# Pair attention over 2048 rows of 40 fields: weighted sums split between VectorE and ScalarE, window extension by GpSimd-issued transfers, shift 20 per eight steps, two folded pairs a round

## The diff under test

- Weighted sums of rounds 0 to 14: VectorE no longer sums (four multiply-and-sum instructions a round); it multiplies weights and Gram entries of both duos in two instructions (`weight_round`), and ScalarE sums 390 values per duo in `add_weighted`, two instructions a round. The last round keeps the old form.
- The extension of chunks 3 and on (20 fields behind the 40) is a transfer from SBUF to SBUF, issued by GpSimd, and no VectorE copy. The transpose of those chunks is issued four steps earlier.
- Shift 20 is one VectorE instruction per chunk, in place of one per four steps, once groups are of four steps.
- Two pairs of steps a round (steps 14, 15 and 20, 21) are folded in place of one (16, 17); each is scored 7 steps after its first. No plain score stands behind steps 12 and 14 of a round (before: 13). The ring of `hidden` has 8 tiles in place of 6.

```diff
@@ -50,7 +50,7 @@
     SINGLE_STEPS = 4
     PAIR_STEPS = 32
 
-    RING = 6
+    RING = 8
     INNER_RING = 16
     XT_RING = 3
     SCALED_RING = 2
@@ -108,7 +108,7 @@
         hidden = [sb(f"hidden{s}", [P, STEP]) for s in range(RING)]
         logits = sb("logits", [P, PAIRS])
         weight = sb("weight", [P, PAIRS])
-        weighted = sb("weighted", [P, HALF])
+        weighted = sb("weighted", [P, PAIRS])
         exp_bias = sb("exp_bias", [P, STEP_DUOS])
 
 
@@ -154,6 +154,7 @@
         slots_filled = sem("slots_filled")
         slots_emptied = sem("slots_emptied")
         xt_ready = sem("xt_ready")
+        rest_copied = [sem(f"rest_copied{s}") for s in range(2)]
         scaled_ready = sem("scaled_ready")
         gram_stored = [sem(f"gram_stored{s}") for s in range(2)]
         gram_loaded = sem("gram_loaded")
@@ -169,6 +170,9 @@
         bias_ready = sem("bias_ready")
         exp_done = sem("exp_done")
         sums_done = sem("sums_done")
+        round_weighted = sem("round_weighted")
+        sums_added = sem("sums_added")
+        stats_cleared = sem("stats_cleared")
         down_ready = sem("down_ready")
         scale_ready = sem("scale_ready")
         exp_scaled = sem("exp_scaled")
@@ -190,7 +194,8 @@
         inner_counts = {}
         made = 0
         for first, steps in group_at.items():
-            extra = 1 if steps > 1 or first % 2 == 0 else 0
+            whole_chunk = steps == CHUNK_STEPS // 2
+            extra = 1 if (first % CHUNK_STEPS == 0 if whole_chunk else steps > 1 or first % 2 == 0) else 0
             for s in range(first, first + steps):
                 inner_counts[s, 0] = made + 1 + extra
                 inner_counts[s, 1] = made + 2 + extra
@@ -200,13 +205,13 @@
             return inner_counts[s, half]
 
 
-        FOLD_AT = [16]
+        FOLD_AT = [14, 20]
         FOLD_ROUND = 1
         FOLD_ADD_AT = 8
-        FOLD_SCORE_AT = 5
+        FOLD_SCORE_AT = 7
         folded = [r * ROUND_STEPS + at for r in range(FOLD_ROUND, ROUNDS) for at in FOLD_AT]
         fold_of = {t + part: (t, part) for t in folded for part in range(2)}
-        SCORE_GAPS = (13,)
+        SCORE_GAPS = (12, 14)
         plain = [s for s in range(STEPS) if s not in fold_of]
         scores_between, scores_behind, scored = {}, {}, []
         for s in range(STEPS + 1):
@@ -228,14 +233,15 @@
             return sum(s < r * ROUND_STEPS for s in scored)
 
 
-        TURN_AT = -6
+        TURN_AT = -10
+        COPY_FROM = 3
         SPREAD_AT = -2
         GRAM_AT = -3
 
         gram_after = {n * CHUNK_STEPS + GRAM_AT: n for n in range(2, CHUNKS)}
         gram_after.update({3: 0, 7: 1})
-        turn_after = {n * CHUNK_STEPS + TURN_AT: n for n in range(2, CHUNKS)}
-        turn_after[4] = 1
+        turn_after = {n * CHUNK_STEPS + TURN_AT: n for n in range(COPY_FROM, CHUNKS)}
+        turn_after.update({4: 1, 10: 2})
         spread_after = {n * CHUNK_STEPS + SPREAD_AT: n for n in range(1, CHUNKS)}
 
 
@@ -255,10 +261,10 @@
 
 
         MAX_AT = 7
-        SUMS = 2 * STEP_DUOS
         MEND_AT = -4
         EXP_AT = [4, 5]
-        SUMS_AT = [13, 14]
+        WEIGHTED_AT = 13
+        ADDED_AT = [18, 19]
 
         x_chunks = x.rearrange("(h c b) f e -> h c (b f) e", h=2, b=CHUNK_DUOS)
         y_dram = y.rearrange("(a r k) o -> r a (k o)", a=2, k=ROUND_DUOS)
@@ -302,7 +308,7 @@
                 for parity in range(2):
                     sp.wait_ge(gram_stored[parity], 16 * GRAM_STORES * CHUNKS_PER_ROUND // 2 * (r + 1))
                 if r:
-                    sp.wait_ge(sums_done, SUMS * r)
+                    sp.wait_ge(round_weighted, 2 * r)
                 for j in range(STEP_DUOS):
                     sp.dma_start(gram[:, j * SPAN * FIELDS:(j + 1) * SPAN * FIELDS],
                                  gram_dram[r, j].rearrange("h a k i n -> (h a k) (i n)")).then_inc(gram_loaded, 16)
@@ -379,6 +385,7 @@
             pool.wait_ge(w1_ready, 2)
             nc.gpsimd.tensor_tensor(w1_sized[:, :], w1_turned[:, :], size[:, :], ALU.mult).then_inc(windows_ready, 1)
             pool.wait_ge(windows_ready, 1)
+            nc.gpsimd.memset(stats[:, 3 * STEP_DUOS:4 * STEP_DUOS, :], 0.0).then_inc(stats_cleared, 1)
             nc.gpsimd.memset(sign_window[:, :], 0.0).then_inc(windows_ready, 1)
             pool.wait_ge(columns_ready, 1)
             for quadrant in range(P // QUAD):
@@ -387,6 +394,11 @@
                 at = QUAD - 1 + quadrant % 2
                 nc.gpsimd.tensor_copy(sign_window[rows, at:at + 1], columns[rows, 3 * QUAD:3 * QUAD + 1]).then_inc(
                     windows_ready, 1)
+
+            for n in range(COPY_FROM, CHUNKS):
+                pool.wait_ge(x_turned, n + 2)
+                whole = xt[n % XT_RING][:, :].rearrange("p (d f) -> p d f", f=EXT)
+                pool.dma_start(whole[:, :, FIELDS:EXT], whole[:, :, 0:SPAN]).then_inc(rest_copied[n % 2], 16)
 
         @block.tensor
         def _(pe):
@@ -563,6 +575,11 @@
                                      bias=exp_bias[:, j:j + 1],
                                      accum_out=stats[:, STEP_DUOS + j, r:r + 1]).then_inc(exp_done, 1)
 
+            def add_weighted(r, j):
+                act.wait_ge(round_weighted, 2 * (r + 1))
+                nc.scalar.activation(weighted[:, j * HALF:(j + 1) * HALF], weighted[:, j * HALF:(j + 1) * HALF],
+                                     ACT.Copy, accum_out=stats[:, 2 * STEP_DUOS + j, r:r + 1]).then_inc(sums_added, 1)
+
             def mend_gram(r):
 
                 act.wait_ge(gram_loaded, 32 * (r + 1))
@@ -614,6 +631,9 @@
                     r, after = (s - EXP_AT[j]) // ROUND_STEPS, (s - EXP_AT[j]) % ROUND_STEPS
                     if r > 0 and after == 0:
                         exp_of_round(r - 1, j)
+                    r, after = (s - ADDED_AT[j]) // ROUND_STEPS, (s - ADDED_AT[j]) % ROUND_STEPS
+                    if r > 0 and after == 0:
+                        add_weighted(r - 1, j)
             for j in range(STEP_DUOS):
                 exp_of_round(ROUNDS - 1, j)
 
@@ -632,6 +652,7 @@
                     dve.wait_ge(x_loaded[n % 2], 64 * (n // 2 + 1))
                 if n >= XT_RING:
                     dve.wait_ge(slots_filled, count_to("gram", n - XT_RING))
+                    dve.wait_ge(inner_ready, inner_to((n - XT_RING + 1) * CHUNK_STEPS - 1, 1))
                 duos = slice(first * BLOCK // FIELDS, last * BLOCK // FIELDS)
                 whole = xt[n % XT_RING][:, :].rearrange("p (d f) -> p d f", f=EXT)
                 nc.vector.transpose(whole[:, duos, 0:FIELDS],
@@ -647,6 +668,8 @@
             def scale_rows(n):
                 if n == 1:
                     dve.wait_ge(wl_ready, 1)
+                if n >= COPY_FROM:
+                    dve.wait_ge(x_turned, n + 2)
                 if n >= SCALED_RING:
                     dve.wait_ge(slots_filled, count_to("gram", n - SCALED_RING))
                 whole = xt[n % XT_RING][:, :].rearrange("p (d f) -> p d f", f=EXT)
@@ -674,15 +697,21 @@
                     dve.wait_ge(xt_ready, 1)
                 elif s == FIRST_DUOS // STEP_DUOS:
                     dve.wait_ge(rest_extended, 1)
+                elif in_chunk == 0 and n < COPY_FROM:
+                    dve.wait_ge(xt_ready, n + 1)
                 elif in_chunk == 0:
-                    dve.wait_ge(xt_ready, n + 1)
+                    dve.wait_ge(rest_copied[n % 2], 16 * ((n - COPY_FROM) // 2 + 1))
                 if s >= INNER_RING:
                     dve.wait_ge(slots_filled, count_to("layer", s + steps - 1 - INNER_RING, 1))
                 to = (s % INNER_RING) * STEP
                 at = in_chunk * STEP_DUOS * EXT
                 for half in range(2):
                     shifts_to_19(to, at, steps * STEP_DUOS, xt[n % XT_RING], half)
-                    if half == 0 and (steps > 1 or s % 2 == 0):
+                    if half == 0 and steps == CHUNK_STEPS // 2:
+                        if in_chunk == 0:
+                            dve.wait_ge(slots_filled, count_to("layer", s + CHUNK_STEPS - 1 - INNER_RING, 1))
+                            shift_20(to, at, CHUNK_DUOS, xt[n % XT_RING])
+                    elif half == 0 and (steps > 1 or s % 2 == 0):
 
                         shift_20(to, at, max(steps, 2) * STEP_DUOS, xt[n % XT_RING])
 
@@ -730,6 +759,23 @@
                 dve.wait_ge(bias_ready, r + STEP_DUOS)
                 keep_max(r)
 
+            def weight_round(r):
+                main, skip = SHIFTS * SPAN, FIELDS + 1
+                dve.wait_ge(exp_done, 2 * (r + 1))
+                dve.wait_ge(gram_mended, r + 1)
+                if r:
+                    dve.wait_ge(sums_added, 2 * r)
+                nc.vector.tensor_tensor(
+                    window_view(weighted, 0, [[HALF, STEP_DUOS], [SPAN, SHIFTS], [1, SPAN]]),
+                    window_view(weight, 0, [[HALF, STEP_DUOS], [SPAN, SHIFTS], [1, SPAN]]),
```

(20 more changed lines are left out.)

## The program it belongs to

```
p = x[:, ROW, :]          # x is 2048 x 40 x 64; ROW, COL are the 780 pairs i < j
q = x[:, COL, :]
inner = p * q
h = relu(einsum('bpe,he->bph', inner, W1) + b1)
logits = einsum('bph,oh->bpo', h, W2) + b2
attn = softmax(logits, axis=1)
pooled = sum(inner * attn, axis=1)
y = pooled @ Wl.T + bl
```

## Where the time went without the edit

| | before |
|---|---|
| median of 3 executions | 1078.07 us (1077.74 to 1078.3) |
| profiled execution, own time / span | 1078.68 us / 1076.9 us |
| granted TensorE clock | 0.997 |
| TensorE busy | 1068.5 us (99%) |
| TensorE weight load busy | 527.8 us (49%) |
| VectorE busy | 1032.9 us (96%) |
| ScalarE busy | 945.6 us (88%) |
| GpSimd busy | 17.4 us (2%) |
| DMA packets | 304448, 51.28 MB |
| chain that ended last | TensorE 96%, VectorE 3% |

### Its profile

One profiled execution on the slowest core, in us unless ns is written; L12 is line 12 of the kernel. 1 busy time (PEld: TensorE's weight loads), 2 busy tenths in 40 slices (PEclk: granted clock), 3 DMA queues, 4 the chain that ended last, 5 costly groups with the idle time before them and its releaser, 6 DMA issues.

```text
span 1076.9 us, 61911 instructions
## 1 busy us (share of the span) xinstructions
PE 1068.5 (99%) x28470; PEld 527.8 (49%) x28470; DVE 1032.9 (96%) x791; ACT 945.6 (88%) x1188; POOL 17.4 (2%) x25
## 2 busy tenths in 40 slices
PE   9999999999999999999999999999999999999997
PEld 4544444444444544445445544455444444554455
DVE  8999999999999999999999999999999999999993
ACT  6889898898988989889898998989889898898986
POOL 5100000000000000000000000000000000000000
PEclk9999999999999999999999999999999999999998
DMA  4231312313213222132222322223231322313201
GB/s 63 43 71 29 70 30 37 74 31 67 44 27 70 36 63 42 29 68 44 56 40 32 66 43 61 37 33 67 40 67 31 69 34 37 74 27 70 31 13 39
DMA packets 304448, 51.28 MB, mean 48 GB/s; under 512 B 300096, under 2 KB 300096, under 8 KB 304192
## 3 DMA queue, kind: packets, MB, share of 16 engines
q1 hardware_dynamic: 302688, 47.16, 24.9%
q10 hardware_dynamic: 1504, 0.17, 0.1%
HBM read 34.16 MB, written 13.12 MB: 44 GB/s over the span
## 4 chain that ended last, share of the span: by engine, by line
PE 96%; DVE 3%; ACT 0%; issue 0%; POOL 0%; POOLq 0%; ACTq 0%; DVEq 0%
PE slot L446 58%; PE logit_bank L473 29%; PE slot L409 4%; PE slot L427 4%; DVE inner L664 2%; PE logit_bank L482 0%; ACT hidden L543 0%; PE slot L510 0%; DVE xt L637 0%; DVE weighted L738 0%; DVE inner L657 0%; DVE x_scaled L653 0%; ACT weight L562 0%; DVE xt L645 0%; DVE exp_bias L728 0%
## 5 line engine op out<-in xcount | busy, mean ns | idle before, releaser
L543 ACT ACTIVATE hidden<-slot,b_col 128x780 f32<-128x780 f32 x963 | 821.1, 910 | 92.1 <-PE slot L446 91.7
L664 DVE TENSOR_TENSOR inner<-xt 128x3040 f32<-128x3040 f32 (+2 forms) x276 | 849.4, 3080 | 0.8 <-ACT xt L578 0.3
L446 PE MATMUL slot<-inner,w_turned 64*32 64x390 f32 x15424 | 737.9, 488 | 0.5 <-DVE inner L664 0.4
L446 PEld LDWEIGHTS slot<-inner,w_turned 64*32 64x32 f32 x15424 | 298.5, 107 | 310.7 <-issue 253.4
L473 PE MATMUL logit_bank<-hidden,w_window 64*32 64x390 f32 x7712 | 420.4, 487 | 0.2 <-ACT hidden L540 0.2
L473 PEld LDWEIGHTS logit_bank<-hidden,w_window 64*32 64x32 f32 x7712 | 152.0, 105 | 165.5 <-ACT hidden L543 69.3
L409 PEld LDWEIGHTS slot<-xt,x_scaled 64*40 64x40 f32 x4096 | 45.8, 117 | 41.7 <-issue 40.8
L528 ACT COPY gram_rows<-slot 128x640 f32<-128x640 f32 x64 | 44.3, 693 | 19.2 <-PE slot L409 18.9
L543 ACT ACTIVATE hidden<-slot,columns 128x780 f32<-128x780 f32 x60 | 51.4, 907 | 7.6 <-PE slot L427 7.6
L637 DVE STREAM_TRANSPOSE xt<-x_rows 128x640 f32<-128x640 f32 (+1 forms) x65 | 53.7, 827 | 2.5 <-DMA x_rows<-in_r_x 2.5
L409 PE MATMUL slot<-xt,x_scaled 64*40 64x40 f32 x4096 | 53.6, 205 | 0.7 <-issue 0.4
(11 more groups left out here) (56 smaller groups left out, 80.9 us busy)
## 6 DMA issues: line engine op xcount, KB each, us to landing
x_rows<-in_r_x SPq DMA_DIRECT2D x252, 80.0 KB, 2.4
gram<-gram_dram SPq DMA_DIRECT2D x32, 400.0 KB, 3.7
gram_dram<-gram_rows SPq DMA_DIRECT2D x512, 12.5 KB
gram_dram<-gram_rows SPq DMA_DIRECT2D x256, 25.0 KB
x_rows<-in_r_x ACTq DMA_DIRECT2D x2, 60.0 KB, 2.2
x_rows<-in_r_x SPq DMA_DIRECT2D x2, 60.0 KB, 2.8
x_rows<-in_r_x SPq DMA_DIRECT2D x2, 20.0 KB, 1.7
x_rows<-in_r_x ACTq DMA_DIRECT2D x2, 20.0 KB, 2.1
```

Source lines behind the costliest of these rows:

```text
L446: last = nc.tensor.matmul(banks[to:to + QUAD, ab * BANK:ab * BANK + HALF], w1_turned[rows, part * QUAD:(part + 1) * QUAD], inner[rows, at: ...
L543: nc.scalar.activation(hidden[s % RING][:, half * PAIRS:(half + 1) * PAIRS].rearrange("p (a n) -> p a n", a=2), banks_of("layer", s, half) ...
L664: nc.vector.tensor_tensor(window_view(inner, to + half * HALF, [[PAIRS, duos], [SPAN, SHIFTS], [1, SPAN]]), window_view(fields, at + half ...
```

## Measured

Change in run time: +0.24%.

| | before | after |
|---|---|---|
| median | 1078.48 us (11 executions, 1077.74 to 1080.2) | 1081.4 us (11 executions, 1078.85 to 1084.35) |
| ratio after / before | | 1.0024, 95% interval 1.0014 to 1.0034 |
| profiled execution, own time / span | 1078.68 / 1076.9 us | 1078.85 / 1077.0 us |
| rounds 1 to 14, median (range) | 66.18 us (66.17 to 66.80) | 66.16 us (65.80 to 66.92) |
| round 0 | 69.1 us | 70.2 us |

The changed kernel is slower by 2.9 us, although TensorE issues 240 matmul records fewer. Its profiled execution was the fastest of its eleven, so its trace shows too little of the loss rather than too much. Its executions spread over 5.5 us, those before over 2.5. The lengths of rounds are from the start of the first layer to the start of the first layer 32 steps on, counted from TensorE's records.

The account below looks back on a forecast made before the run. TensorE was taken to bound the kernel, busy 65.94 of 66 us a round, VectorE close behind. 1078.1 - 9.8 (scores saved) + 1.5 (given back) = 1069.8, say 1069.5 us; range 1066.5 to 1075.0.

Parts of the forecast that it names:

- The step that failed: GpSimd-issued extension transfers: two product groups, some 14 us, to land in; expected in time, with no cost entered in the sum.
- The way to a slower end that it named: GpSimd-issued transfer of 80-byte pieces lands late for VectorE; 61 chunks each wait 0.4 us, near 1085 us; slower 0.08.
- The score saved: TensorE, rounds 1 to 15: one score fewer in each, 0.65 us apiece, 9.8 us on the path setting the end.
- What comes back: Steps without a score: TensorE's layers 1.3 us, ScalarE's ReLUs about 1.7; allowed 0.1 us a round, 1.5 in all.
- VectorE's sum: VectorE per round: copies, sums and fused shift 20 save, products and second fold add; 1.1 us less, 63.1 us.
- The fused product of weights and Gram entries: VectorE, each round: a product of 760 values and a short one, about 1.0 us by the same rate.

## Looking back

### Why the prediction was wrong

The prediction was 1069.5 us, 9 us faster; the change made the kernel 2.9 us slower, 1081.4 us against 1078.5.

**The main cause.** The GpSimd-issued transfers that extend the windows cost 6.3 us, though nobody waits for them: with them alone left out (the columns that they fill then hold old data, so it serves for timing only), the changed kernel took 1075.1 us. They are issued with the loads of x and of the Gram rows, 57 of 61 within 3 us of one, and then the packets that bring TensorE its instructions, 256 in each, land late: less than 1.6 us ahead of need 33 times in the changed kernel, against 8 without the transfers and 6 before the change. In the clearest case TensorE stands still for 0.78 us in the middle of a Gram matrix and goes on 1.44 us behind the landing of a packet. Gram matrices suffer most (3.0 of the 4.5 us by which the traces with and without transfers differ in rounds 1 to 15): 64 weight loads and 64 matmuls are used up there in 0.83 us. Step by step, 2.7 of those 4.5 us stand in the steps with a late packet; how the transfers cost the other 1.8 us no run shows. Volume alone does not do it: the same 61 transfers into an unused tile, added to the kernel before at moments away from the loads, cost 1.6 us. With the transposes moved four steps earlier, so that the same transfers met the loads, it cost 4.4 us more, 3.2 of it outside round 0, with 22 late packets for 7.

**The step that failed.** The forecast asked of the transfers only whether they would land before VectorE needs them, expected that they would, and put no price on them. They did land in time; VectorE waited for none. What it left out is that TensorE's instructions come by DMA as well. Of the 11.9 us between forecast and result the transfers are 6.3; even without them the kernel would have taken 1075.1 us, just above the forecast range, by the terms below. The way to a slower end that it named, VectorE waiting 0.4 us a chunk and 1085 us, came near the time by luck: VectorE never waited for a transfer. Nor does its sum come out: 61 waits of 0.4 us are 24 us, which on 1069.5 makes 1094; and by the forecast's own figures, 63.1 us of VectorE for 65.4 of TensorE in a round of four chunks, such waits would have gone into the slack. When each transfer was held back until the loads of x two chunks on had landed, it did occur: VectorE waited 143.5 us for them, and the kernel took 1212 us.

**The score saved: right.** 0.65 us a round was forecast for the second fold. Without transfers the median round went from 66.46 us with one fold to 65.81 with two, and the time from 1084.8 to 1075.1 us, 9.7 us for a forecast of 9.8. That the net figure comes so near is in part chance: both of these kernels give back about 0.29 us a round to ScalarE, in different places (with one fold, where its two new sums fall beside the step without a score), and so it cancels in the difference.

**What comes back: right in kind, too small.** The forecast allowed 0.1 us a round for steps without a score, in which ScalarE's two ReLUs are longer than TensorE's two layers. Against the round before the change, 66.18 us, one score less would be 65.52; 65.81 was measured without transfers. (One score is 0.66 us by the steps with and without, 1.97 and 1.31 us.) So 0.29 us a round comes back, 4.3 us in all instead of 1.5; 0.26 of it is in one place, two steps without a score around a Gram matrix, where ScalarE works through ten ReLUs and a copy with hardly a gap.

**Round 0: left out.** It took 1.3 us longer even without transfers (70.4 for 69.1 us). The transpose of chunk 3, four steps earlier, now stands ahead of the scaling of chunk 2, and step 13, whose Gram matrix needs that, lasts 3.64 us for 3.16 in the two traces. Moving the transposes alone, in the kernel before with unused transfers, made round 0 1.2 us longer and this step 4.59 us for 2.86. The rest of round 0 was not taken apart by a run.

**VectorE's sum: the saving did not come, without consequence.** 1.1 us less a round was forecast, to 63.1; the mean over rounds 1 to 14 is 64.74 us for 64.65 before. The forecast held that the change had to relieve VectorE as well to be worth anything; the second fold paid without it. The fused product of weights and Gram entries was put at 1 us by the rate of the contiguous products; it took 1.6 us for 760 values, 2.1 ns each, where the products of pairs took 1.1 (3.32 us for 3040). The multiply-and-sum that it replaces also took 2.3 ns a value, 0.87 us for 380, which stood in the rows read before the forecast. It did not matter, since from round 3 on every layer found its products ready 4.4 us or more ahead.

The account from 1078.4 us: second fold -9.8, given back in ScalarE-bound steps +4.3, round 0 +1.3, a remainder of +0.9 (what is left to the 1075.1 us measured without transfers; the last round and scattered stalls, not taken apart), transfers +6.3; in sum +3.0. The measured ratio of 1.0024 has an interval of 1.0014 to 1.0034, that is 1.5 to 3.7 us.

**What stays open.** How a fetch is held up, whether in the queue of its DMA engine or by the request itself coming late, the trace does not tell: 16 of the 33 late packets of the changed kernel have next to no other packet in flight in the 1.5 us ahead of their start. Late packets also go with stretches in which TensorE uses its instructions up quickly: 256 in 3.8 us in the median, against 5.1 us for the others. But the density is not the cause of their rise: with and without the transfers 59 packets fall in stretches under 4.1 us, and 21 of them are late with the transfers, 4 without. The Trainium skill, in DMA: Bandwidth & Descriptors, section SWDGE vs HWDGE vs iDMA, says that each DMA engine takes its queues in turn. Packets of a third queue could then lengthen a fetch; but the median packet of instructions only went from 0.99 to 1.08 us, so no run here shows that this is the whole of it. The earlier transposes without any transfer were not run in the kernel before. Whether the same transfer issued by SyncE would cost less was not tried.

### What to carry to other kernels

A transfer that nobody waits for need not be free when TensorE is busy 99% of the time: TensorE's instructions come by DMA too, and the same 61 transfers cost 1.6 us or 4.8 us by what else was issued at their moment. Before work goes from an engine to a queue, look for idle time of TensorE that the profile puts down to "issue", in the middle of work that waits for nothing, find the instruction queue's packets ahead of it, and see which loads the new transfers will meet. And where TensorE gets lighter step by step, compare ScalarE's work in each such step, since the average over a round hides the places where it is the longer one.

### What the runs showed of the hardware

- TensorE's instructions arrived in packets of 16 KB, 256 records each, every 4.5 us (median, changed kernel); in the kernels whose VectorE kept ahead, every gap over 0.45 us between two records of TensorE from 60 to 1060 us, twelve in four traces, began behind instruction 192 of such a block (from 0) and ended 1.3 to 1.6 us after the last packet had landed.
- Sixty-one transfers of 160 KB, same shapes, cost 1.6 us at one moment and 4.8 (3.2 more, outside round 0) at another, at the same total of DMA traffic (200 and 202 us with 14 or more packets in flight).
- A VectorE product of weights and a diagonal of the Gram rows took 2.1 ns a value (1.6 us for 760), one of contiguous fields 1.1 ns (3.32 us for 3040).
